# Summing the weights' row squares over the partitions on GpSimd instead of TensorE, in a tower of patch embedding, attention and mixture of experts

## The chip, the cores and the metric

One NeuronCore of one Trainium2 chip. The metric is the time of one execution on the device, in microseconds (us); less is better. Engines: PE is TensorE (PEld its weight loads), DVE is VectorE, ACT is ScalarE, POOL is GpSimd, SP is SyncE, which issues most DMAs.

## What is computed

64 images of 3 x 96 x 96 are cut into 36 patches each, so there are 2304 tokens of width C = 192. Per image:

```python
h = x @ W + b                                   # patch embedding
h = layernorm(h + attention(h))                 # 12 heads of 16; diagonal scores scaled by 1 - temperature
h = layernorm(h + ffn(h))
# ffn: one shared expert over all tokens, and 8 routed experts, two per token
# score = sqrt(softplus(h @ gate_w)); top 2; their scores, normalised, weight the experts' outputs
# expert(x) = (silu(min(x @ W1, 10)) * clip(x @ W3, -10, 10)) @ W2,  inner width 768
```

The part that the change touches is not in the reference. The kernel keeps the weights of the nine experts (the shared one and eight routed) as pairs of 16-bit numbers, a high part and a rest, and before it splits an expert's weights it scales them by a power of two that is found from the sum of the squares of all of them. That sum is what is computed in another way after the change.

## The kernel before, in words

The work has three stages.

**Attention groups.** The images go in GROUPS = 8 groups of eight, g = 0 to 7; groups 1 to 6 are a hardware loop on PE and DVE, groups 2 to 6 on POOL and ACT. In each, PE computes for half h = 0, 1 of the images `scores(g, h)` (L526), between whose small matmuls it puts the patch embedding of group g+1 (L487); then `probsT(g, 0)` (L544, transposes of the normalised probabilities), `project(g+1, 0)` (L502), `heads(g, 0)` (L562), `probsT(g, 1)`, `project(g+1, 1)`, `heads(g, 1)`, `values(g+1)` (L513) and `proj(g)` (L574, L577). The router of the group before (L586, L595) lies between. Each engine runs its instructions in program order, so this order is fixed. DVE masks the scores, takes their maximum and subtracts it (`mask_max`, L930 to L938), ACT takes the exponential (L767), DVE sums and inverts (`sums`, L943, L945), and POOL multiplies by the inverse: `normalise(g, 0)` and `normalise(g, 1)`, L1396. `probsT(g, h)` on PE waits for `normalise(g, h)` on POOL.

POOL's own order in a group is `normalise(g, 0)`, `normalise(g, 1)`, `scores_sqrt(g-1)` (L1403, a power of one half for the router), `rstd(g)` (L1412, a power of minus one half for the layernorm, which waits for DVE's L975), and `h0b_out(g+1)` (L1387, four TENSOR_SCALARs that add the bias of the projection to the next group's tokens). The next group begins with `normalise(g+1, 0)`.

**One expert's weights per group.** While group g runs, expert g's weights are split. SP has loaded them to `stage` in two parts (L357, L361). ACT's `weights_squares(g)` (L807) squares both parts with a sum along each row, so `wsq` holds 128 x 2 numbers; this is the end of ACT's group g-1. `weights_sum(g, wtotal)` on PE (L603) multiplies a 128 x 128 matrix of ones with the two columns of `wsq`, so each of the 128 rows of one PSUM column gets the total. It stands inside `scores(g, 0)`, behind the 14th of its 16 small matmuls. DVE's `weights_scale(g)` (L1061 to L1071, behind `mask_max(g, 0)`) makes the power of two from it in six small instructions, each of which waits for the one before. Then ACT writes the high parts (`weights_hi`, L800) and DVE the rests (`weights_lo_main` L1075, `weights_lo_tail` L1082), of which L1075 reads two SBUF tensors of 128 x 2688.

**Expert tiles.** Tiles of 128 tokens: tiles 0 to 11 with the shared expert, while the routing is worked out and POOL scatters the rows to the experts (L1438, 36 indirect DMAs); then 43 routed tiles; then tiles 12 to 17 with the shared expert, beside which POOL gathers the routed results (L1454, 36 indirect DMAs) and DVE combines them (L1324) and normalises (L1340). The ninth expert's weights (e = E = 8) are scaled among the first tiles: `weights_sum(E, wtotal_last)` in `D` of PE, in the step of tile COUNT_AT + 1 = 4, and `weights_scale(E)` on DVE before that step's `y_add`. POOL's order there is `scores_sqrt(7)`, a DMA of the last choices to DRAM (L1424), a DMA of all choices back (L1429), the 36 scatters, the 36 gathers with `final_rstd(0)` (L1445) behind the 32nd of them, and `final_rstd(1)` and `(2)` at the end. `final_norm(0)` on DVE (L1340) waits for `final_rstd(0)`, and DVE's later `combine`s are queued behind it.

Of the kernel before, what the change touches and what calls it, by code (L numbers as in the profile page):

```python
# [28 lines left out]
ALU = mybir.AluOpType  # L29
# [25 lines left out]
E, I = 8, 768  # L55
# [48 lines left out]
def build_program(nc, xT, params, consts, w_all, out, xbuf, dbuf, ybuf, rbuf):  # L104
# [8 lines left out]
    with ctx:  # L113
# [5 lines left out]
        wsq = sb("wsq", [128, 2])  # L119
        wstat = sb("wstat", [128, 4])  # L120
# [5 lines left out]
        ones = sb("ones", [128, 128])  # L126
# [81 lines left out]

        wtotal = bank[5][:, 500:501]
        wtotal_last = bank[6][:, 256:257]  # L210
# [132 lines left out]
        COUNT_AT = 3  # L343
# [131 lines left out]
        def _(pe):  # L475
# [41 lines left out]
            def scores(g, h, between=None):  # L517
                if h == 0:
                    pe.wait_ge(s_q, g * 2 + 2)
                    pe.wait_ge(s_k, g * 2 + 2)  # L520
                n = 0
                for tp in range(2):
                    for b in range(4):
                        for j in range(2):
                            im, at = h * 4 + b, (tp * 4 + b) * N
                            m = pe.matmul(bank[4 + 2 * h + j][0:ROWS, at:at + N],  # L526
                                          qblk[64 * j:64 * j + 48, tp, im, :],
                                          kT[64 * j:64 * j + 48, tp, im * N:(im + 1) * N], start=True, stop=True)
                            n += 1
                            if n == 16:  # L530
                                m.then_inc(s_S, 1)
                            if h == 0 and n == 14:
                                weights_sum(g, wtotal)
                            if between and n in EMBED_AFTER:
                                between(EMBED_AFTER.index(n))
# [64 lines left out]
            def weights_sum(e, o):  # L600
                pe.wait_ge(s_wm, e * 2 + 2)
                for part in range(2):
                    m = pe.matmul(o, ones[:, :], wsq[:, part:part + 1], start=(part == 0), stop=(part == 1),  # L603
                                  skip_group_check=True)
                m.then_inc(s_wM, 1)

# [49 lines left out]
            def D(i, off, summing=False):  # L656
# [3 lines left out]
                if summing:  # L660
                    weights_sum(E, wtotal_last)
# [12 lines left out]
            def step(i, b, prev, cur, more=True, counting=False, summing=False):  # L674
# [8 lines left out]
                D(i - 1, prev, summing)  # L683
# [44 lines left out]
            for i in range(1, COUNT_AT + 2):  # L728
                step(i, i % 2, shared, shared, counting=(i == COUNT_AT), summing=(i == COUNT_AT + 1))
# [185 lines left out]
        def _(dve):  # L915
# [142 lines left out]
            def weights_scale(e, total):  # L1058

                dve.wait_ge(s_wM, e + 1)  # L1060
                V.tensor_scalar(wstat[:, 0:1], total, 2.0 ** -120, None, ALU.max).then_inc(s_wst, 1)  # L1061
                dve.wait_ge(s_wst, e * 4 + 1)
                V.tensor_scalar(wstat[:, 1:2].bitcast(I32), wstat[:, 0:1].bitcast(I32), 1, 0x3F800000,
                                ALU.logical_shift_right, ALU.bitwise_and).then_inc(s_wst, 1)
                dve.wait_ge(s_wst, e * 4 + 2)
                V.tensor_scalar(wstat[:, 2:3], wstat[:, 1:2], 2.0 ** 64, None, ALU.mult).then_inc(s_wst, 1)
                dve.wait_ge(s_wst, e * 4 + 3)
                V.tensor_copy(rscale[:, bass.ds(e, 1)], wstat[:, 2:3])
                V.reciprocal(wstat[:, 3:4], wstat[:, 2:3]).then_inc(s_wst, 1)
                dve.wait_ge(s_wst, e * 4 + 4)  # L1070
# [22 lines left out]
            def group(g, start=False, last=False):  # L1093
# [7 lines left out]
                weights_scale(g, wtotal)  # L1101
# [179 lines left out]
            for i in range(3, STRAIGHT):  # L1281
# [4 lines left out]
                if i == COUNT_AT:  # L1286
                    both_choices()
                    positions()
                if i == COUNT_AT + 1:
                    dve.wait_ge(s_yd, i)  # L1290
                    weights_scale(E, wtotal_last)
                y_add(i - 1, i - 1)
                if i == COUNT_AT + 2:
# [77 lines left out]
        def _(pool):  # L1371
# [26 lines left out]

            def scores_sqrt(g):
# [6 lines left out]
            def group(g, start=False, last=False):  # L1406
# [6 lines left out]
                if not last:  # L1413
                    h0b_out(g + 1)

            h0b_out(0)
            group(0, start=True)
            group(1)
            with pool.Fori(2, GROUPS - 1) as g:
# [10 lines left out]
                         rbuf.rearrange("(k p) n -> p k n", p=XT)).then_inc(s_rin, 16)  # L1430

# [117 lines left out]
```

## Time and profile before

| what | value |
|---|---|
| median of 3 runs | 743.23 us (737.01 to 748.81) |
| profiled execution, its own time | 737.01 us |
| its span in the profile | 735.2 us |
| mean granted clock of TensorE | 0.898 |
| busy share PE, PEld, DVE, ACT, POOL | 88, 65, 65, 44, 25% |
| attention groups | up to about 317 us of the span |
| first tiles and routing | about 317 to 396 us |
| routed tiles | about 396 to 667 us |
| last tiles, combination, output | about 667 to 735 us |

The span is the profile's time from the first to the last instruction; 1.8 us of the execution's own time lie around it. Busy shares are means over stages with different limits. An engine's idle time is put down to what ended it: `[7.33 <-DVE arena L945]` behind a row says that the engine sat idle for 7.33 us ahead of it and that DVE's instruction of line 945 ended that. L12 is line 12 of the kernel; a group of rows xN is N instructions merged. Instructions of a sequencer alone are listed under PEq, POOLq and so on, and do not count as busy.

### The profile page before, as it was taken

The page shows a single profiled execution, that of the slowest core. Times are in us where ns is not written, and L with a number is a line of the kernel's source. Part 1 is how long each engine was busy: PE and PEld are TensorE (multiplying, and loading weights), DVE is VectorE, ACT ScalarE, POOL GpSimd, SP SyncE. Part 2 cuts the span into 40 slices and gives each one's busy share as a digit, 9 for nine tenths or more (in the row PEclk, how much of TensorE's full clock was granted, in tenths as well). Part 3 has the DMA queues.
Part 4 walks back from the last instruction along what each step waited for, and adds up shares of the span by engine and source line. Part 5 has one row for each costly group of instructions (what it writes and reads, how often), then busy time and mean ns, then how long its engine had stood idle before and what let it go on. Part 6 is the DMA issues. An engine that isn't in the chain of part 4 may idle for free.

```text
span 735.2 us, 15889 instructions
## 1 busy us (share of the span) xinstructions
PE 644.6 (88%) x4798; PEld 477.1 (65%) x4799; DVE 477.9 (65%) x1116; ACT 320.1 (44%) x564; POOL 184.5 (25%) x153
## 2 busy tenths in 40 slices
PE   4999899999999998798786999999999999999800
PEld 2657586767676778666564777777777777777600
DVE  0264747676757577678794766666666666667936
ACT  0343635364545446274522444454544444445300
POOL 1121242424242424423873000000000000004771
PEclk9959878989698967599998999999999999999965
DMA  6132332433333324252222111111111111112233
GB/s 259 54 101 79 124 93 79 138 120 97 123 94 123 94 75 109 83 163 58 83 84 60 28 39 37 37 37 43 37 43 38 38 37 37 37 37 70 76 85 92
DMA packets 51383, 57.85 MB, mean 79 GB/s; under 512 B 14544, under 2 KB 47728, under 8 KB 50080
## 3 DMA queue, kind: packets, MB, share of 16 engines
q1 hardware_dynamic: 47792, 50.22, 22.6%
q0 software_dynamic: 3568, 7.33, 3.4%
q8 instruction: 13, 0.21, 0.1%
q14 instruction: 10, 0.08, 0.0%
HBM read 41.78 MB, written 15.75 MB: 78 GB/s over the span
## 4 chain that ended last, share of the span: by engine, by line
PE 60%; POOL 15%; issue 13%; DVE 8%; DMA 2%; ACT 1%; POOLq 0%; SPq 0%; DVEq 0%; ACTq 0%
PE bank L643 21%; PE bank L664 9%; PE bank L487 7%; POOL dbuf L1438 5%; PE bank L653 5%; POOL stage L1454 4%; PE bank L526 4%; PE bank L502 3%; POOL arena L1396 2%; PE bank L513 2%; POOL rout L1403 2%; PE bank L574 2%; PE bank L562 2%; PE bank L631 1%; PE bank L544 1%
## 5 line engine op out<-in xcount | busy, mean ns | idle before, releaser
L643 PE MATMUL bank<-W,arena 128*128 (+1 forms) x1220 | 212.8, 331 | 0.0
L643 PEld LDWEIGHTS bank<-W,arena 128*128 128x128 f16 x1220 | 121.0, 99 | 74.8 <-issue 4.8
L664 PE MATMUL bank<-W,arena 128*128 (+1 forms) x1098 | 102.0, 248 | 8.6 <-DVE arena L1133 8.6
L1454 POOL DMA_INDIRECT stage<-ybuf,pos x36 | 36.1, 1002 | 286.1 <-DMA ybuf<-arena 275.6
L664 PEld LDWEIGHTS bank<-W,arena 128*128 128x128 f16 x1098 | 93.1, 99 | 17.3 <-DVE arena L1133 10.2
L1133 DVE SCALAR_TENSOR_TENSOR arena<-bank,sct,arena 128x384 f16<-128x384 f32 x86 | 49.1, 613 | 73.6 <-ACT arena L853 73.6
L487 PE MATMUL bank<-arena,par 128*96 128x288 f32 x192 | 71.8, 468 | 10.5 <-DMA con<-consts 10.1
L1147 DVE SCALAR_TENSOR_TENSOR arena<-arena 128x384 f32<-128x384 f32 x122 | 68.2, 559 | 4.2
L847 ACT ACTIVATE arena<-bank,sct 128x384 f32<-128x384 f32 x86 | 49.9, 580 | 43.2 <-PE bank L643 41.6
L1396 POOL TENSOR_TENSOR arena<-arena 108x576 f32<-108x576 f32 x16 | 40.4, 2527 | 112.6 <-DVE arena L945 112.6
L526 PEld LDWEIGHTS bank<-arena 48*108 48x108 f32 x512 | 41.4, 181 | 38.5 <-issue 37.0
L653 PE MATMUL bank<-con,arena 128*128 128x128 f32 x366 | 54.3, 281 | 12.7 <-issue 7.9
L1142 DVE TENSOR_SCALAR arena<-bank,sct 128x384 f32<-128x384 f32 x86 | 58.2, 677 | 9.2 <-PE bank L643 9.0
L502 PE MATMUL bank<-arena,par 96*112 96x288 f32 x128 | 53.6, 588 | 0.6 <-ACT arena L751 0.6
L526 PE MATMUL bank<-arena 48*108 48x36 f32 x512 | 53.7, 279 | 0.0
L653 PEld LDWEIGHTS bank<-con,arena 128*128 128x128 f32 x366 | 39.3, 141 | 21.6 <-DVE arena L1147 19.2
L860 ACT ACTIVATE arena<-bank,sct 128x192 f32<-128x192 f32 x43 | 18.1, 421 | 77.9 <-PE bank L664 77.9
L853 ACT ACTIVATE arena<-bank,sct 128x384 f16<-128x384 f32 x86 | 45.2, 576 | 12.0 <-PE bank L653 12.0
L930 DVE TENSOR_TENSOR arena<-bank,arena 108x288 f32<-108x288 f32 x32 | 13.1, 450 | 55.0 <-PE bank L526 55.0
L1403 POOL TENSOR_TENSOR rout<-rl,phalf 96x24 f32<-96x24 f32 x8 | 33.5, 4186 | 60.9 <-DVE rl L1026 60.9
L1438 POOL DMA_INDIRECT dbuf<-arena,pos x36 | 39.2, 1088 | 19.7 <-issue 10.7
L502 PEld LDWEIGHTS bank<-arena,par 96*112 96x112 f32 x128 | 32.9, 270 | 14.7 <-issue 11.5
(146 smaller groups left out, 890.5 us busy)
## 6 DMA issues: line engine op xcount, KB each, us to landing
stage<-w_all SPq DMA_DIRECT2D x9, 1344.0 KB, 6.0
arena<-xT SPq DMA_DIRECT2D x8, 864.0 KB, 4.7
stage<-w_all SPq DMA_DIRECT2D x9, 768.0 KB, 5.1
arena<-dbuf SPq DMA_DIRECT2D x43, 96.0 KB, 1.9
ybuf<-arena SPq DMA_DIRECT2D x43, 96.0 KB, 1.6
dbuf<-arena SPq DMA_DIRECT2D x6, 672.0 KB, 6.4
xbuf<-arena SPq DMA_DIRECT2D x8, 216.0 KB, 2.3
arena<-xbuf SPq DMA_DIRECT2D x18, 96.0 KB, 2.0
```

The source lines that it names most:

```text
L487: m = pe.matmul(bank[mt][0:HC, 0:GT], wtok[:, c, mt * HC:(mt + 1) * HC], xin[:, c, :], start=(c == 0), stop=(c == KI - 1))
L502: m = pe.matmul(bank[b0 + tp][0:RT, 0:GT], w[0:HC, c, tp, :], hT[:, c, :, 0:N], start=(c == 0), stop=(c == 1))
L526: m = pe.matmul(bank[4 + 2 * h + j][0:ROWS, at:at + N], qblk[64 * j:64 * j + 48, tp, im, :], kT[64 * j:64 * j + 48, tp, im * N:(im + 1) * ...
L643: m = pe.matmul(bank[2 * k + n][:, 0:I // 2], xT16[:, b, lo, tail, :], W16[:, bass.ds(off + at + col, I // 2)], start=(z == 0), stop=(z == ...
L653: m = pe.transpose(bank[4 + q][:, c * XT:(c + 1) * XT], hh[:, ic * 128:(ic + 1) * 128], ident)
L664: m = pe.matmul(bank[6][:, 0:C], hhT[:, lo, ic, :], W16[:, bass.ds(off + at + ic * C, C)], start=(ic == 0 and z == 0), stop=(ic == IC - 1 ...
L847: AC.activation(sg[:, n * (I // 2):(n + 1) * (I // 2)], bank[n][:, 0:I // 2], ACT.Silu, scale=col).then_inc(s_sg, 1)
L1142: V.tensor_scalar(up[:, part], bank[2 + n][:, 0:I // 2], hi, lo, ALU.min, ALU.max).then_inc(s_up, 1)
L1147: V.scalar_tensor_tensor(out=hh[:, part], in0=sg[:, part], scalar=SILU_LIMIT, in1=up[:, part], op0=ALU.min, op1=ALU.mult).then_inc(s_h, 1)
L1396: PO.tensor_tensor(s, s, ssum[:, h, :].rearrange("p (s o) -> p s o", o=1).to_broadcast([ROWS, 16, N]), ALU.mult).then_inc(s_pn, 1)
L1438: PO.indirect_dma_start(dbuf[:, :], bass.IndirectOffsetOnAxis(ap=pos[:, c, k:k + 1], axis=0), h1[:, k, :], None).then_inc(s_scat, 16)
L1454: PO.indirect_dma_start(fin[:, k % FS, c, :], None, ybuf[:, :], bass.IndirectOffsetOnAxis(ap=pos[:, c, k:k + 1], axis=0)).then_inc(s_f[k % ...
```

## The change

PE's `weights_sum` goes, with the two PSUM columns for its result and the place in `scores` and `D` where it stood. POOL gets a `weights_sum(e)` that calls `partition_all_reduce` with add on `wsq` (128 x 2) into a new tile `wsum` (128 x 2): each of its rows gets both column totals. In POOL's program it stands between `rstd(g)` and `h0b_out(g+1)` for expert g+1, behind `h0b_out(0)` for expert 0, and behind the DMA of L1429, ahead of the scatters, for the last expert. DVE's `weights_scale` has one instruction more, which adds the two totals, and reads SBUF instead of PSUM; for the last expert it comes behind `y_add` instead of ahead of it, and the wait for `s_yd` that stood before it is dropped. The tile `ones` shrinks to one column.

```diff
-        ones = sb("ones", [128, 128])
+        wsum = sb("wsum", [128, 2])
+        ones = sb("ones", [128, 1])
...
-        wtotal = bank[5][:, 500:501]
-        wtotal_last = bank[6][:, 256:257]
...
@@ scores, on PE
-                            if h == 0 and n == 14:
-                                weights_sum(g, wtotal)
...
-            def weights_sum(e, o):
-                pe.wait_ge(s_wm, e * 2 + 2)
-                for part in range(2):
-                    m = pe.matmul(o, ones[:, :], wsq[:, part:part + 1], start=(part == 0), stop=(part == 1),
-                                  skip_group_check=True)
-                m.then_inc(s_wM, 1)
...
@@ D, on PE
-                if summing:
-                    weights_sum(E, wtotal_last)
...
@@ on DVE
-            def weights_scale(e, total):
+            def weights_scale(e):
                 dve.wait_ge(s_wM, e + 1)
-                V.tensor_scalar(wstat[:, 0:1], total, 2.0 ** -120, None, ALU.max).then_inc(s_wst, 1)
-                dve.wait_ge(s_wst, e * 4 + 1)
+                V.tensor_tensor(wstat[:, 0:1], wsum[:, 0:1], wsum[:, 1:2], ALU.add).then_inc(s_wst, 1)
+                dve.wait_ge(s_wst, e * 5 + 1)
+                V.tensor_scalar(wstat[:, 0:1], wstat[:, 0:1], 2.0 ** -120, None, ALU.max).then_inc(s_wst, 1)
+                dve.wait_ge(s_wst, e * 5 + 2)
...
@@ on DVE, the straight tiles
+                y_add(i - 1, i - 1)
                 if i == COUNT_AT + 1:
-                    dve.wait_ge(s_yd, i)
-                    weights_scale(E, wtotal_last)
-                y_add(i - 1, i - 1)
-                if i == COUNT_AT + 2:
+                    weights_scale(E)
+                elif i == COUNT_AT + 2:
                     weights_lo_main(E)
...
@@ on POOL
+            def weights_sum(e):
+                wait_apart(pool, s_wm, e * 2 + 2)
+                PO.partition_all_reduce(wsum[:, :], wsq[:, :], 128, bass.bass_isa.ReduceOp.add).then_inc(s_wM, 1)
...
                 PO.tensor_tensor(rstd, veps, mhalf[0:TM, 0:GTILES], ALU.pow).then_inc(s_rstd, 1)
                 if not last:
+                    weights_sum(g + 1)
                     h0b_out(g + 1)
 
             h0b_out(0)
+            weights_sum(0)
             group(0, start=True)
...
                          rbuf.rearrange("(k p) n -> p k n", p=XT)).then_inc(s_rin, 16)
+            weights_sum(E)
```

## Rows read from the trace of the kernel before

**Rows 1.** The page: busy us (share of the span) and instructions of each engine.

```profile
PE 644.6 (88%) x4798; PEld 477.1 (65%) x4799; DVE 477.9 (65%) x1116; ACT 320.1 (44%) x564; POOL 184.5 (25%) x153
```

**Rows 2.** The chain of waits around the 14th matmul of scores(4, 0): start, us.

```profile
178.62 0.54 PE bank L603 x4
```

**Rows 3.** Timeline, group 3's end and group 4: start us, us, engine, line.

```profile
174.16 0.19 ACT L807 ACTIVATION_READ_ACCUMULATOR W<-stage 128x1 f32 x1
174.20 0.85 POOL L1412 TENSOR_TENSOR arena<-arena,mhalf 96x3 f32<-96x3 f32 x1 [1.80 <-DVE arena L975]
175.04 2.50 POOL L1387 TENSOR_SCALAR arena<-arena,par 96x144 f32<-96x144 f32 x4
182.78 0.15 DVE L1061 TENSOR_SCALAR wstat<-bank 128x1 f32<-128x1 f32 x1
184.87 1.16 POOL L1396 TENSOR_TENSOR arena<-arena 108x576 f32<-108x576 f32 x1 [7.33 <-DVE arena L945]
189.36 1.67 PE L544 MATMUL bank<-con,arena 108*128 108x108 f32 x8 [0.54 <-ACT rl L788]
191.94 3.02 DVE L1075 SCALAR_TENSOR_TENSOR W<-stage,wscale,W 128x2688 f32 x1
192.02 3.94 POOL L1396 TENSOR_TENSOR arena<-arena 108x576 f32<-108x576 f32 x1 [6.00 <-DVE arena L945]
```

**Rows 4.** The line of h0b_out, all its instructions: ns min/median/max, first and last start.

```profile
L1387 POOL TENSOR_SCALAR arena<-arena,par x32: 632/636/665, 19.2 to 285.4; 96x144 f32<-96x144 f32 x32
L1387 POOLq MODIFY_POOL_CONFIG  x2: 3/6/8, 2.6 to 2.6; - x2
```

**Rows 5.** Timeline, the start of the kernel on POOL.

```profile
2.50 0.11 POOL L1375 MEMSET mhalf<- 128x24 f32 x1
19.17 2.52 POOL L1387 TENSOR_SCALAR arena<-arena,par 96x144 f32<-96x144 f32 x4 [16.56 <-ACT arena L751]
37.99 1.16 POOL L1396 TENSOR_TENSOR arena<-arena 108x576 f32<-108x576 f32 x1 [16.30 <-DVE arena L945]
```

**Rows 6.** DMA issues: KB each, median us from issue to landing.

```profile
par<-params SPq DMA_DIRECT2D x1, 1424.0 KB, 6.3
con<-consts SPq DMA_DIRECT2D x1, 247.5 KB, 8.4
```

**Rows 7.** Timeline, other groups: their rstd on POOL and their PE waits.

```profile
64.83 0.88 POOL L1412 TENSOR_TENSOR arena<-arena,mhalf 96x3 f32<-96x3 f32 x1 [12.72 <-DVE arena L975]
80.31 0.93 PE L544 MATMUL bank<-con,arena 108*128 108x108 f32 x8 [0.54 <-ACT rl L788]
87.06 1.67 PE L544 MATMUL bank<-con,arena 108*128 108x108 f32 x8 [2.56 <-POOL arena L1396]
104.53 0.85 POOL L1412 TENSOR_TENSOR arena<-arena,mhalf 96x3 f32<-96x3 f32 x1 [6.48 <-DVE arena L975]
161.27 1.52 PE L544 MATMUL bank<-con,arena 108*128 108x108 f32 x8 [0.88 <-POOL arena L1396]
211.02 0.85 POOL L1412 TENSOR_TENSOR arena<-arena,mhalf 96x3 f32<-96x3 f32 x1 [2.47 <-DVE arena L975]
282.69 0.85 POOL L1412 TENSOR_TENSOR arena<-arena,mhalf 96x3 f32<-96x3 f32 x1 [2.48 <-DVE arena L975]
292.04 1.70 PE L544 MATMUL bank<-con,arena 108*128 108x108 f32 x8 [0.49 <-ACT rl L788]
298.00 1.67 PE L544 MATMUL bank<-con,arena 108*128 108x108 f32 x8 [1.10 <-POOL arena L1396]
```

**Rows 8.** Timeline, POOL ahead of the scatters.

```profile
333.95 1.29 POOL L1429 DMA_DIRECT2D par<-rbuf  x1 [1.71 <-DMA rbuf<-rout]
344.22 1.07 POOL L1438 DMA_INDIRECT dbuf<-arena,pos  x1 [8.98 <-DVE pos L1231]
```

**Rows 9.** Timeline, the gathers and final_rstd(0).

```profile
710.93 1.38 POOL L1445 TENSOR_TENSOR frs<-fve,mhalf 128x6 f32<-128x6 f32 x1
712.34 2.08 DVE L1340 TENSOR_SCALAR arena<-arena,fmv,frs 128x192 f32<-128x192 f32 x6 [11.16 <-POOL frs L1445]
```

More of the change, by code:

```diff
@@ L654, in H, with D @@
                     m.then_inc(s_hd, 1)
-            def D(i, off, summing=False):
+            def D(i, off):
                 pe.wait_ge(s_hlo, i * 2 + 2)
@@ L672, in expert_of, with step @@
                 return pe.value_load(tile_w[0:1, bass.ds(i - SH1, 1)], min_val=0, max_val=E * WF)
-            def step(i, b, prev, cur, more=True, counting=False, summing=False):
+            def step(i, b, prev, cur, more=True, counting=False):
                 prev, cur = prev(i - 1), cur(i)
@@ L682, in step @@
                     counts(i)
-                D(i - 1, prev, summing)
+                D(i - 1, prev)
             pe.wait_ge(s_par, 32)
@@ L728, in _ @@
             for i in range(1, COUNT_AT + 2):
-                step(i, i % 2, shared, shared, counting=(i == COUNT_AT), summing=(i == COUNT_AT + 1))
+                step(i, i % 2, shared, shared, counting=(i == COUNT_AT))
             tiles_from(pe, COUNT_AT + 2, SH1, lambda i, b: step(i, b, shared, shared))
@@ L1055, in choice @@
                 assert n[0] == ROUTE_G
-            def weights_scale(e, total):
+            def weights_scale(e):
                 dve.wait_ge(s_wM, e + 1)
-                V.tensor_scalar(wstat[:, 0:1], total, 2.0 ** -120, None, ALU.max).then_inc(s_wst, 1)
-                dve.wait_ge(s_wst, e * 4 + 1)
+                V.tensor_tensor(wstat[:, 0:1], wsum[:, 0:1], wsum[:, 1:2], ALU.add).then_inc(s_wst, 1)
+                dve.wait_ge(s_wst, e * 5 + 1)
+                V.tensor_scalar(wstat[:, 0:1], wstat[:, 0:1], 2.0 ** -120, None, ALU.max).then_inc(s_wst, 1)
+                dve.wait_ge(s_wst, e * 5 + 2)
                 V.tensor_scalar(wstat[:, 1:2].bitcast(I32), wstat[:, 0:1].bitcast(I32), 1, 0x3F800000,
                                 ALU.logical_shift_right, ALU.bitwise_and).then_inc(s_wst, 1)
-                dve.wait_ge(s_wst, e * 4 + 2)
+                dve.wait_ge(s_wst, e * 5 + 3)
                 V.tensor_scalar(wstat[:, 2:3], wstat[:, 1:2], 2.0 ** 64, None, ALU.mult).then_inc(s_wst, 1)
-                dve.wait_ge(s_wst, e * 4 + 3)
+                dve.wait_ge(s_wst, e * 5 + 4)
                 V.tensor_copy(rscale[:, bass.ds(e, 1)], wstat[:, 2:3])
                 V.reciprocal(wstat[:, 3:4], wstat[:, 2:3]).then_inc(s_wst, 1)
-                dve.wait_ge(s_wst, e * 4 + 4)
+                dve.wait_ge(s_wst, e * 5 + 5)
                 V.tensor_scalar(wscale[:, 0:1], wstat[:, 3:4], WS, None, ALU.mult).then_inc(s_ws, 1)
@@ L1100, in group @@
                 mask_max(g, 0)
-                weights_scale(g, wtotal)
+                weights_scale(g)
                 sums(g, 0)
```

## Prediction

> **What bounds the kernel now.** The page comes first [rows 1]: PE is busy for 88% of the span, POOL for 25%. By these shares work moved from PE to POOL looks free. But a share is a mean over stages, so the second view is the timeline of one attention group [rows 3]. There PE goes through a fixed order, and POOL stands in it: after `rstd` at 174.20 (this group's end) POOL does `h0b_out` (2.50), then waits 7.33 for DVE and does `normalise(0)` at 184.87, and PE's first transposes of its result come at 189.36, released by ACT (the router's logits), not by POOL. So from the start of `rstd` to those transposes pass 15.16 us, and POOL is not what ends them. The second `normalise` (192.02) is often late: PE waited for POOL 2.56, 0.88 and 1.10 us there [rows 7]. The third view is the chain of waits: it holds the four small matmuls of `weights_sum` with 0.54 us in a group [rows 2]. The fourth is the line of `h0b_out` [rows 4], which has a pair of instructions that count as no work: MODIFY_POOL_CONFIG x2, at 2.6 us, on POOL's queue, behind the MEMSETs and ahead of the first TENSOR_SCALAR. They are the only two of the run. I read them as POOL fetching the code for its arithmetic instructions, once, since after that it needs nothing else until the end.
>
> **The change part by part.**
>
> *PE loses its sums.* 0.54 us in each of eight groups, on the chain [rows 2]: -4.3 us, if nothing else is late at the transposes. The ninth, among the tiles, lies beside POOL's scatters and is worth 0.
>
> *DVE gains one small instruction.* Six of 0.15 us become seven; one step of the wait chain is some 0.2. It lies ahead of `sums(0)`, whose product waits on POOL anyway: 0. The addition's order and the later place of the last `weights_scale` (behind one `y_add`) are also 0: the weights of that expert are first used in routed tiles that start fifty us later. `ones` in one column saves part of a MEMSET: 0. The SP queue and the loads are not moved.
>
> *POOL gains nine all-reduces of 2 columns.* The trace has none. Bounds: 0.1 (a MEMSET [rows 5]) and 3.94 us (POOL's product of 108 x 576 beside a busy DVE [rows 3]). It is 128 x 2 numbers; the nearest is the smallest arithmetic instruction of that queue, 0.64 [rows 4]. I take 0.6. Its input is ready: ACT's squares end at 174.35, before `rstd` ends at 175.05 [rows 3].
>
> *Its code.* This decides. If the all-reduce is not in the code that TENSOR_SCALAR and TENSOR_TENSOR use, a MODIFY_POOL_CONFIG pair must stand ahead of each all-reduce and another ahead of the next TENSOR_SCALAR or TENSOR_TENSOR. In the group loop that is two changes of code per group, each time round: `rstd`, change, all-reduce, change, `h0b_out`, `normalise(0)`. I hold this for very likely: the one pair in the trace [rows 4] shows that the arithmetic is not resident by itself, and a reduction across partitions is a different kind of code from what streams along them. What a pair costs the trace doesn't show, as the instructions take 3 to 8 ns and the fetch is hidden: POOL idled until 19.17 for ACT. Bounds: 0 and 16.6 us (2.6 to 19.2 [rows 4, 5]). Between these I go by what else was read from DRAM in the same three microseconds: 6.3 and 8.4 us [rows 6], mean 7.3. I take 7.3 for each.
>
> The Trainium skill ("GPSIMD Engine Reference", section 2.1 Instruction dispatch) says the first call of a freshly loaded kernel also pays an instruction-memory load of about 6 us (5.95), with no visible instruction for it. No run here shows that price yet; the trace agrees with it so far that its pair fits into 16.6 us. By 5.95 a pair the kernel would come out near 765 (estimate from that page), since then POOL is hardly late in the middle groups.
>
> *One middle group*, counted from the start of `rstd` [rows 3]: 0.85 + 7.3 + 0.6 + 7.3 + 2.50 = 18.55, where `normalise(0)` can start, instead of 10.67. That is 192.75 on the clock of group 4. The DVE's long L1075 starts at 191.94 (0.5 earlier without PE's sums: 191.4) and ends 3.02 later, 194.4. The second `normalise` of before started 0.08 us behind the start of L1075 and took 3.94 instead of 1.16, so it ended 1.0 us behind it. The first one now meets the same: it ends at 195.4, PE's transposes start at 195.55 instead of 189.36. Delay: 6.2 us. The total for `weights_scale` comes at 174.20 + 0.85 + 7.3 + 0.6 = 182.95, against 182.78 of before: nothing.
>
> The Trainium skill ("GPSIMD Engine Reference", section 8 Key points) has the rule behind that: GpSimd shares its SBUF interfaces with VectorE and contends with DVE instructions that have two SBUF inputs, as L1075 has. The trace agrees: 3.94 against 1.16 us [rows 3]. Without it this group's delay would be 4.7 instead of 6.2.
>
> All that follows in the group hangs on these transposes, and the next `rstd` moves with them. So the delay is paid in each group. The middle groups take 36.82 (174.20 to 211.02) or, three of five, 2 us less; five from 104.53 to 282.69 are 178.2 [rows 3, 7]. The shorter ones have the wait of 0.88 for the second `normalise` and the faster clock. PE will now idle for some 7 us ahead of the transposes, and after an idle stretch it is slower: eight transposes took 0.93 with 0.54 idle ahead of them, and 1.67 behind 2.56 [rows 7], as at the granted level of 1.2 GHz instead of 2.4. I take 36.82 for all: 5 x (36.82 + 6.2) = 215.1, so **+36.9**.
>
> *From group 0 to 1*: `rstd` at 64.83, transposes at 80.31, 15.48 between. 21.35 now, +5.9, less the 2.56 that PE waited later for the second `normalise`, which comes right behind the first now: **+3.3**. *From group 6 to 7* nothing is embedded and only 9.35 us pass (282.69 to 292.04). Then 18.55 + 1.16 + 0.14 = 19.85: +10.5, less 1.10: **+9.4**.
>
> *Expert 0*: 7.3 + 0.6 + 7.3 = 15.2 us in POOL's idle time of 16.30 [rows 5]: 0; if ACT's squares come late in it, 1 or 2, with PE still busy. *The last expert*: POOL is free at 333.95 + 1.29 = 335.24, the all-reduce ends at 343.1, the scatters start at 344.22 when DVE has the positions [rows 8]: 0. Here cover is thin: 1.1 us; above 8.4 a pair, the excess delays all 36 scatters, and the routed tiles wait for these.
>
> *The tail.* Scatters and gathers need no arithmetic code, so the change back stands ahead of the first TENSOR_TENSOR after them: `final_rstd(0)` at 710.93, between gathers that run back to back, with DVE waiting 11.16 us for it and four gathers and all later combines behind it [rows 9]. No cover at all: **+7.3**.
>
> **Sum**: 36.9 + 3.3 + 9.4 + 7.3 = 56.9; -0.5 for PE's sum in group 0, the only one that still counts: +56.4. Against the profiled execution (735.2 span and 1.8 around it, 737.0) that is 793.4. The three runs have a median 6 us higher, 743.2, by which it would be 799.6. I take 795.
>
> **Rivals.**
>
> *Same code, no pair.* If the all-reduce is in the code already loaded, POOL's 0.6 us lies in its 7.33 of idle time and PE's 4.3 us are gained: 737.0 - 4.3 = 733, or 739 from the median. For it: only two MODIFY_POOL_CONFIGs in 735 us [rows 4]. Against: that this kernel never asked for another kind. This is the case on the other side. It decides through one place, the 15.16 us: POOL needs 5.25 of them without the pairs, so 9.9 are free, and up to 4.9 us a pair (4.6 with PE's 0.54 gone) the middle groups lose nothing. At 2 us a pair only the tail would pay (+2) and the total is still under 743.
>
> *Short pairs*, 5 to 6.5 us. At 6: `normalise(0)` starts at +15.95, before L1075 does, and ends at +17.1; delay 2.1 to 2.6. 5 x 2.3 = 12, up to 6 for the clock, +6.8 for groups 6 to 7, +6 tail: 25 to 31, so 762 to 774 (from the run or the median). For it: the 7.3 is from a stretch in which SP loaded everything at once [rows 6]; a pair in the loop stands where it loads little.
>
> *Long pairs*, 10 us. `normalise(0)` ends at +25.1: delay 10.1, so 5 x 10.1 + 6 = 56.5, +7.2, +14.8, +10, and +1.6 at the scatters: 90, so 827 to 833. For it: SP's loads of weights and routing run beside the pair at 335.
>
> *PE is what is relieved*: POOL's waits hidden, more than 2% faster. It would take 15 us, and the removed work is 5. Hardly possible.
>
> **How the numbers follow.** Forecast (6.5 to 9 us a pair, 775 to 810): 0.56. Short pairs: 0.20. Long: 0.13. No pair or hidden: 0.09. Faster by over 2%: 0.02. The 2% are about what a measurement of this kernel can tell from no change (15 us; its three runs spread 12). Short pairs end under 758 in a tenth of the cases. So faster 0.02, same 0.11, slower 0.87. The range leaves out the no-pair case and half of the long one, and takes in most of the short: 757 to 828.
>
> **What would show it.** MODIFY_POOL_CONFIG at two lines, 38 of them (one pair at the start, two for each sum); POOL's gap from the end of `rstd` to `h0b_out` about 15 us; `normalise(0)` at 18.5 behind `rstd` and taking some 3 us; PE's transposes released by POOL, with some 7 us of idle time; rstd-to-rstd 43 us; the granted clock lower in all groups; scatters where they were relative to the positions; a gap of 7 ahead of `final_rstd(0)`. Wrong, if the pair is absent, or if the all-reduce itself takes several us, or if the gap ahead of `h0b_out` is under 10.

## The result, and the profile of the changed kernel

Before 745.83 us (median of 4 runs, 737.01 to 748.81), after 771.69 us (767.3 to 772.91); the ratio is 1.04 with an interval of 1.030 to 1.050, so the changed kernel is slower. All ratios here leave out executions that ran disturbed, so one can differ from the quotient of the medians beside it.

The page of after, busy time and the chain that ended last:

```profile
span 762.7 us, 15902 instructions
PE 625.1 (82%) x4762; PEld 463.4 (61%) x4763; DVE 480.6 (63%) x1125; ACT 321.7 (42%) x564; POOL 189.1 (25%) x162
PE 47%; issue 27%; POOL 14%; DVE 6%; ACT 2%; DMA 2%; POOLq 1%; SPq 0%; DVEq 0%; ACTq 0%
```

And the chain that ended last in before:

```profile
PE 60%; POOL 15%; issue 13%; DVE 8%; DMA 2%; ACT 1%; POOLq 0%; SPq 0%; DVEq 0%; ACTq 0%
```

PE fell from 88% to 82% of the span [rows 1], and POOL stayed at 25%: its new time counts as no work. It shows in the chain as "issue", time in which an engine waited for nothing that the profile shows: 27%, where it was 13%. The line of the all-reduce, all its instructions, and two lines of the waits by engine, line and releaser (total us, times, longest). L1390 is the all-reduce and L1376 is `h0b_out`:

```profile
L1390 POOLq MODIFY_POOL_CONFIG  x18: 8/8/37, 21.4 to 353.7; - x18
L1390 POOL PARTITION_ALL_REDUCE wsum<-wsq x9: 405/406/409, 30.1 to 359.7; - x9
...
POOL arena L1376 <- issue: 48.9, 7, 7.2
POOL wsum L1390 <- issue: 48.1, 8, 6.4
```

With the pairs at `h0b_out` (L1376, x16), `normalise` (x2) and `final_rstd` (x2) these are 38 instructions, 19 pairs, where before had one pair [rows 4]. An all-reduce takes 0.41 us. Ahead of eight of the nine POOL sits idle for 5.75 to 6.4 us with no releaser, and ahead of what follows for 6.7 to 7.2. Below, a pair means this pair of MODIFY_POOL_CONFIG instructions together with the idle time behind it. One middle group of after, merged from the timelines of POOL, ACT, PE and DVE; it answers to [rows 3]. L1385 is `normalise`, and L1065 is the long instruction of DVE that was L1075 in before:

```profile
179.52 0.85 POOL L1405 TENSOR_TENSOR arena<-arena,mhalf 96x3 f32<-96x3 f32 x1 [1.87 <-DVE arena L962]
186.12 0.41 POOL L1390 PARTITION_ALL_REDUCE wsum<-wsq  x1 [5.75 <-issue]
187.26 0.15 DVE L1049 TENSOR_TENSOR wstat<-wsum 128x1 f32<-128x1 f32 x1
193.24 2.77 POOL L1376 TENSOR_SCALAR arena<-arena,par 96x144 f32<-96x144 f32 x4 [6.71 <-issue]
195.97 1.15 POOL L1385 TENSOR_TENSOR arena<-arena 108x576 f32<-108x576 f32 x1
196.12 0.89 ACT L738 ACTIVATE arena<-bank,par 96x288 f32<-96x288 f32 x2 [4.87 <-POOL arena L1376]
196.97 0.18 ACT L775 COPY rl<-bank 96x24 f32<-96x24 f32 x1
197.25 0.67 ACT L754 ACTIVATE arena<-arena 108x576 f32<-108x576 f32 x1
197.40 1.67 PE L540 MATMUL bank<-con,arena 108*128 108x108 f32 x8 [4.09 <-ACT rl L775]
198.98 3.02 DVE L1065 SCALAR_TENSOR_TENSOR W<-stage,wscale,W 128x2688 f32 x1
199.06 3.94 POOL L1385 TENSOR_TENSOR arena<-arena 108x576 f32<-108x576 f32 x1 [1.94 <-DVE arena L932]
216.87 0.85 POOL L1405 TENSOR_TENSOR arena<-arena,mhalf 96x3 f32<-96x3 f32 x1 [1.87 <-DVE arena L962]
```

From the start of `rstd` to PE's transposes (L540) pass 17.88 us, where it was 15.16: 2.7 more. `h0b_out` starts 13.72 behind `rstd` and ends at 196.01. It holds ACT: its `hT_out` (L738) overwrites the tokens that `h0b_out` reads, waits for it, and sits idle 4.87 us. The logits' copies (L775) are queued behind it, and they are what PE waits for. POOL's own path is as long: `normalise(0)` ends at 197.12, the copies at 197.15. ACT's second exponential (L754) comes behind the copies, DVE's sums behind that, and only then L1065: at 198.98, 1.9 us after the end of `normalise(0)`.

The groups by windows, columns as on the page with the granted clock third from the right; first two of after, then two of before:

```profile
97.90:141.90 44.00, 38.88 (x244) 28.89 (x243) 24.19 (x67) 17.11 (x26) 13.60 (x10) 0.73 0.29 91
...
179.50:216.90 37.40, 31.64 (x246) 23.05 (x243) 25.12 (x67) 18.18 (x29) 13.33 (x10) 0.91 0.35 107
```

```profile
139.40:174.20 34.80, 33.38 (x248) 24.64 (x247) 24.16 (x66) 17.54 (x28) 12.59 (x9) 0.90 0.38 115
174.20:211.00 36.80, 36.26 (x249) 26.47 (x247) 24.23 (x66) 17.53 (x28) 12.62 (x8) 0.81 0.36 108
```

In after the groups up to 6 take 37.2 to 38.0 us at a granted clock of 0.91, but for one that took 44.0 at 0.73. In before three of the five middle groups take 34.8 or 34.9 at 0.90 and two 36.8 at 0.81. These clocks are means over a group: a lower one says that more of it ran at the lower of TensorE's two levels, 1.2 instead of 2.4 GHz. The group 6 to 7 and the tail (for [rows 7] and [rows 9]):

```profile
306.64 4.21 POOL L1376 TENSOR_SCALAR arena<-arena,par 96x144 f32<-96x144 f32 x4 [7.23 <-issue]
312.11 1.68 PE L540 MATMUL bank<-con,arena 108*128 108x108 f32 x8 [11.32 <-POOL arena L1385]
...
730.84 0.95 POOL L1450 DMA_INDIRECT stage<-ybuf,pos  x1 [0.30 <-issue]
738.75 1.37 POOL L1441 TENSOR_TENSOR frs<-fve,mhalf 128x6 f32<-128x6 f32 x1 [6.96 <-issue]
740.15 1.83 DVE L1329 TENSOR_SCALAR arena<-arena,fmv,frs 128x192 f32<-128x192 f32 x6 [18.11 <-POOL frs L1441]
```

The profiled spans differ by 27.5 us. By the starts of `rstd` and of the indirect DMAs they split into: up to the first `rstd` -4.4; group 0 to 1 -2.2; the five middle groups +16.1 (194.3 against 178.2); 6 to 7 +8.6 (38.4 against 29.7); to the first scatter +1.6; to the first gather +1.2; from there to the end +6.6. The two gains at the front go with the granted clock: 0.88 and 0.75 from 20 to 40 and from 40 to 64 us in before, 1.00 and 0.86 in after, and then 0.83 against 0.91 for group 0 to 1.

### The profile page after: what moved, and what is told of

Same layout as the page of the kernel before. It is cut to its first block, busy times and chain, and to the rows that moved or that the text cites. A ratio compares the mean times of both kernels' runs of the same rounds, so it can differ in the third digit from the quotient of the medians.

```text
span 762.7 us, 15902 instructions
## 1 busy us (share of the span) xinstructions
PE 625.1 (82%) x4762; PEld 463.4 (61%) x4763; DVE 480.6 (63%) x1125; ACT 321.7 (42%) x564; POOL 189.1 (25%) x162
## 4 chain that ended last, share of the span: by engine, by line
PE 47%; issue 27%; POOL 14%; DVE 6%; ACT 2%; DMA 2%; POOLq 1%; SPq 0%; DVEq 0%; ACTq 0%
PE bank L632 20%; PE bank L651 9%; POOL dbuf L1434 5%; PE bank L642 5%; POOL stage L1450 4%; PE bank L500 4%; POOL arena L1376 3%; PE bank L485 2%; PE bank L540 2%; PE bank L558 2%; PE bank L620 1%; DMA con<-consts 1%; DVE arena L910 1%; POOL arena L1385 1%; DVE arena L948 1%
## 5 line engine op out<-in xcount | busy, mean ns | idle before, releaser
L485 PE MATMUL bank<-arena,par 128*96 128x288 f32 x192 | 69.0, 452 | 10.5 <-DMA con<-consts 10.1
L524 PEld LDWEIGHTS bank<-arena 48*108 48x108 f32 x512 | 38.3, 176 | 36.5 <-issue 35.0
L540 PE MATMUL bank<-con,arena 108*128 108x108 f32 x128 | 22.5, 343 | 41.5 <-ACT rl L775 23.1
L642 PEld LDWEIGHTS bank<-con,arena 128*128 128x128 f32 x366 | 39.7, 142 | 22.8 <-DVE arena L1137 20.0
L840 ACT ACTIVATE arena<-bank,sct 128x384 f16<-128x384 f32 x86 | 45.3, 577 | 12.5 <-PE bank L642 12.4
L524 PE MATMUL bank<-arena 48*108 48x36 f32 x512 | 49.6, 274 | 0.0
L500 PE MATMUL bank<-arena,par 96*112 96x288 f32 x128 | 45.4, 514 | 0.6 <-ACT arena L738 0.6
L540 PEld LDWEIGHTS bank<-con,arena 108*128 108x128 f32 x128 | 18.2, 193 | 43.4 <-issue 42.6
L1385 POOL TENSOR_TENSOR arena<-arena 108x576 f32<-108x576 f32 x16 | 37.7, 2361 | 23.3 <-DVE arena L932 23.3
```

The source lines that it names most:

```text
L485: m = pe.matmul(bank[mt][0:HC, 0:GT], wtok[:, c, mt * HC:(mt + 1) * HC], xin[:, c, :], start=(c == 0), stop=(c == KI - 1))
L500: m = pe.matmul(bank[b0 + tp][0:RT, 0:GT], w[0:HC, c, tp, :], hT[:, c, :, 0:N], start=(c == 0), stop=(c == 1))
L524: m = pe.matmul(bank[4 + 2 * h + j][0:ROWS, at:at + N], qblk[64 * j:64 * j + 48, tp, im, :], kT[64 * j:64 * j + 48, tp, im * N:(im + 1) * ...
L540: m = pe.transpose(bank[2 + pair][:, (tp * 2 + j) * ROWS:(tp * 2 + j + 1) * ROWS], src, ident[0:ROWS, 0:ROWS])
L642: m = pe.transpose(bank[4 + q][:, c * XT:(c + 1) * XT], hh[:, ic * 128:(ic + 1) * 128], ident)
```

## The experiments

Each ran beside the kernel before, in three sets (1 to 4; 5 to 8; 9 to 11 with the repetition of 1), each on another chip; the medians of before were 740.67, 739.98 and 742.09 us. A difference of medians across two sets is therefore looser than one within a set: the changed kernel itself had 771.69 once and 759.29 in the third set. In the expectations the theory C is that the time goes to the pairs, that is to the change of POOL's code; rivals have letters of their own.

**1. The all-reduce replaced by an instruction of the loaded code (e1_copy).** In the changed kernel, same place and same waits. It leaves out the sum over the partitions: each row of `wsum` gets twice its own squares. The rival P says that the place in POOL's order costs, not the code.

```diff
-                PO.partition_all_reduce(wsum[:, :], wsq[:, :], 128, bass.bass_isa.ReduceOp.add).then_inc(s_wM, 1)
+                PO.tensor_tensor(wsum[:, :], wsq[:, :], wsq[:, :], ALU.add).then_inc(s_wM, 1)
```

> Theory C (code): what costs is the MODIFY_POOL_CONFIG pair on each side of every all-reduce. This kernel is the changed one with POOL's all-reduce replaced by a TENSOR_TENSOR that adds wsq to itself, so the sum over the partitions is left out; place, waits and consumers stay. C expects one pair in the whole run, the rstd-to-h0b_out gap back under 1 us, and 745.8 - 4.3 (PE's sums stay gone) = 741, ratio 0.99 to 1.00. Rival P (place): what costs is POOL's new place in the chain (its wait for ACT's squares, DVE waiting on POOL). P expects 772 as after the change, ratio 1.03 to 1.04.

Measured 725.93 us, ratio 0.984 (0.975 to 0.993). One pair is left, at the start, and in the timeline `h0b_out` follows the sum with no gap:

```profile
168.11 0.85 POOL L1405 TENSOR_TENSOR arena<-arena,mhalf 96x3 f32<-96x3 f32 x1 [1.90 <-DVE arena L962]
168.93 0.19 POOL L1390 TENSOR_TENSOR wsum<-wsq 128x2 f32<-128x2 f32 x1
169.10 2.52 POOL L1376 TENSOR_SCALAR arena<-arena,par 96x144 f32<-96x144 f32 x4
```

P falls: the place costs nothing. But it is not 741: the median is 15 us under that of before (12 by the ratio), and the longest execution, 726.43, is shorter than the shortest of before, 731.84. Something that the change removes was worth more than the 0.5 us that the prediction gave it, and than the 4.3 of this expectation. The repetition (e1_again, in the third set) gave 722.97, 0.977 (0.972 to 0.982).

> e1 once more, as the floor for e9 on the same chip and to see whether 0.984 repeats: 0.98 to 0.99 by theory L (middle groups of 34.2 at a clock of 0.90); 0.994 (4.3 of 740 us) if the first result was luck of the clock.

**2. The kernel before, with all-reduces that nothing reads (e2_beside).** PE's sums stay; POOL does an all-reduce of constants at each of the nine places.

```diff
+            def beside():
+                PO.partition_all_reduce(wsum[:, :], mhalf[:, 0:2], 128, bass.bass_isa.ReduceOp.add)
...
                 if not last:
+                    beside()
                     h0b_out(g + 1)
...
             h0b_out(0)
+            beside()
...
+            beside()
             for q in range(3):
                 pool.wait_ge(s_h1in[q], 16)
```

> The kernel before, PE's sums kept, with an all-reduce of 128 x 2 constants on POOL at the nine places of the change; nobody waits for it and it waits for nobody. C expects 19 pairs, the two gaps of 6 and 7 us around each all-reduce, and the whole cost of the change: 772 plus what PE's sums were worth (0 to 4), so 770 to 778, ratio 1.03 to 1.045. P expects 746, ratio 1.00, since no data passes through POOL.

Measured 788.64 us, ratio 1.073 (1.063 to 1.083), more than the whole change costs and above the 770 to 778 expected. So no reader is needed for the loss; it lies in POOL's queue. That it is above the changed kernel, by 17 us against its first measurement and 29 against the later one, has the same sign as the gain of experiment 1: with PE's sums kept, its groups take 40.5 to 47.5 us at a granted clock of 0.60 to 0.79. POOL's gaps in one of them are 6.02 and 7.77 us.

**3. Only the last expert's sum on POOL (e3_last)**, the eight others on PE as before.

```diff
+                            if h == 0 and n == 14:
+                                weights_sum(g, wtotal)
...
                 if not last:
-                    weights_sum(g + 1)
                     h0b_out(g + 1)
             h0b_out(0)
-            weights_sum(0)
```

> Groups' sums on PE as before, only the last expert's sum on POOL. C expects three pairs, none of which shows but the one ahead of final_rstd(0), 7 us between the gathers: 753, ratio 1.01. P expects 746 (1.00) as the scatters start with the positions either way.

Measured 748.09 us, ratio 1.017 (1.009 to 1.026), by the medians 7.4 us over before. The all-reduce at 341.79 is hidden: POOL waits another 2.05 us behind it for DVE's positions before the first scatter. The change back is not:

```profile
710.85 0.94 POOL L1458 DMA_INDIRECT stage<-ybuf,pos  x1 [0.30 <-issue]
719.12 1.37 POOL L1449 TENSOR_TENSOR frs<-fve,mhalf 128x6 f32<-128x6 f32 x1 [7.33 <-issue]
```

**4. Only the last expert's sum back on PE (e4_groups)**, as one matmul of two columns in `D` of tile 4; DVE adds the columns from PSUM.

```diff
+                if summing:
+                    pe.wait_ge(s_wm, E * 2 + 2)
+                    pe.matmul(wtotal_last, ones[:, :], wsq[:, :], start=True, stop=True,
+                              skip_group_check=True).then_inc(s_wM, 1)
...
-            weights_sum(E)
```

> The changed kernel with only the last expert's sum back on PE. C expects 17 pairs, no gap ahead of final_rstd(0), and 772 - 7 = 765, ratio 1.025 to 1.03; e3's and e4's costs add up to that of the change within 3 us. P expects 772 less nothing, as the last sum is beside other work.

Measured 756.55 us, ratio 1.025 (1.014 to 1.036). From the first gather to the end it took 65.6 us, as before (65.5), against 72.2 of after. The rest of the loss stays in the groups. The median is 8 us under the 765 expected, but the costs of experiments 3 and 4 (7.4 and 15.9 us) add up to 23.3, within 3 of the 25.9 of the change.

**5. The change back moved to where POOL waits (e5_early).** In the changed kernel, one TENSOR_TENSOR of constants that nothing reads, between the scatters and the gathers.

```diff
+            PO.tensor_tensor(early[:, :], mhalf[:, 0:2], mhalf[:, 0:2], ALU.add)
             pool.wait_ge(s_wlo, 2 * (E + 1))
```

> The changed kernel with one TENSOR_TENSOR of 128 x 2 constants more on POOL, behind the scatters and ahead of the wait of the gathers, where POOL idles for 277 us. Theory C: the pair that leads back moves there, the gap of 7 us ahead of final_rstd(0) goes, and the last tile's gathers to the end take 52 instead of 59 us: 772 - 7 = 765. Rival: the gap ahead of final_rstd(0) has another cause (gathers still being written out), and the time stays 772.

Measured 753.19 us (10 runs), ratio 1.022 (1.016 to 1.029). The 6.9 us lie at 411 now, in the 277 us in which POOL waits anyway. The median is 12 us under the 765 expected (see experiment 9). The line of the new instruction, and the timeline of the tail:

```profile
L1444 POOLq MODIFY_POOL_CONFIG  x2: 32/32/32, 411.1 to 411.1; - x2
...
  issue: 6.9, 1
...
727.37 0.94 POOL L1452 DMA_INDIRECT stage<-ybuf,pos  x1 [0.30 <-issue]
728.32 1.40 POOL L1442 TENSOR_TENSOR frs<-fve,mhalf 128x6 f32<-128x6 f32 x1
```

First gather to end: 65.3 us. So the term of the tail is real, and needs no other algorithm, only one instruction placed well.

**6. `h0b_out` ahead of the all-reduce (e6_h0b_first).** The rival A says: the delay reaches PE through ACT's wait for `h0b_out`, and goes if that is first.

```diff
                 if not last:
-                    weights_sum(g + 1)
                     h0b_out(g + 1)
+                    weights_sum(g + 1)
```

> The changed kernel with h0b_out(g+1) ahead of the all-reduce of expert g+1 instead of behind it. After the change two paths end at PE's first transposes within half a us of each other: POOL's h0b_out, ACT's hT_out that waits for it, and ACT's copy of the logits queued behind; and POOL's normalise(0). Here the first is free by 13 us and the second is as long as before (both pairs lie ahead of normalise(0) still), and weights_scale gets its total 2.5 us later, some 1.5 us late. Theory C: the pairs bind by either path, transposes at rstd + 17.7 instead of 17.9, 766 to 774. Rival A: ACT's wait for h0b_out is what binds alone, then transposes come at rstd + 15 and the time is 755.

Measured 764.51 us (5 runs, 761.58 to 776.88), ratio 1.031 (1.023 to 1.038). Rival A, with its 755, falls: order alone gives nothing back beyond what two measurements of the changed kernel differ by. The second change of code then stands ahead of `normalise(0)` instead. In some groups the transposes come 18.15 us behind `rstd`. In others happens what the prediction had for the changed kernel; one of these, from the only profile, that of the longest of the five executions (776.88 us), merged as above:

```profile
222.32 0.85 POOL L1405 TENSOR_TENSOR arena<-arena,mhalf 96x3 f32<-96x3 f32 x1 [5.92 <-DVE arena L962]
231.52 0.41 POOL L1390 PARTITION_ALL_REDUCE wsum<-wsq  x1 [5.82 <-issue]
235.86 0.87 ACT L738 ACTIVATE arena<-bank,par 96x288 f32<-96x288 f32 x2
239.21 3.02 DVE L1065 SCALAR_TENSOR_TENSOR W<-stage,wscale,W 128x2688 f32 x1
239.50 4.86 POOL L1385 TENSOR_TENSOR arena<-arena 108x576 f32<-108x576 f32 x2 [7.58 <-DVE arena L932]
243.39 1.67 PE L540 MATMUL bank<-con,arena 108*128 108x108 f32 x8 [7.28 <-POOL arena L1385]
```

ACT no longer waits, so DVE's L1065 starts 0.29 us ahead of `normalise(0)`, which runs beside it and ends late. The transposes come at +21.07; the prediction had 21.35. In other groups of this run POOL is the first by a little, and then it is DVE's instruction that takes longer (3.75 instead of 3.02) while `normalise(0)` keeps its 1.14:

```profile
195.97 1.14 POOL L1385 TENSOR_TENSOR arena<-arena 108x576 f32<-108x576 f32 x1 [6.80 <-issue]
196.18 3.75 DVE L1065 SCALAR_TENSOR_TENSOR W<-stage,wscale,W 128x2688 f32 x1
```

**7. A second all-reduce in each group (e7_twice)**, behind `h0b_out`, of constants.

```diff
                     weights_sum(g + 1)
                     h0b_out(g + 1)
+                    PO.partition_all_reduce(again[:, :], mhalf[:, 0:2], 128, bass.bass_isa.ReduceOp.add)
```

> The changed kernel with a second all-reduce (of constants, no reader) behind h0b_out, so four changes of code per group instead of two. Theory C: 6.0 + 0.4 + 6.9 = 13.3 us more in seven groups, none of them covered: rstd-to-rstd 50.7, and 772 + 93 = 865, plus or minus 10 for the clock. Rival P (place): 0.4 us in each of seven groups, 775.

Measured 873.32 us, ratio 1.176 (1.166 to 1.185): once there is no cover, two further changes of code in a group cost their full 13 us and more. The groups up to 6 took 53.3 to 55.8 us, 16 to 18 above the 37.5 of after, and the last 52.2, 14 above its 38.4.

**8. PE's sums as mere work (e10_pe_idle_sums).** Experiment 1 raised the question of what its 15 us are. L: PE's small matmuls as work cost them. R: it is the rest of the edit (the wait for ACT's squares, the result in SBUF). To e1_copy the same matmuls are added in the same place, on constants, waiting for nothing and read by nothing.

```diff
+                            if h == 0 and n == 14:
+                                for part in range(2):
+                                    pe.matmul(wtotal, ones[:, :], mhalf[:, part:part + 1], start=(part == 0),
+                                              stop=(part == 1), skip_group_check=True)
```

> e1 with PE's sums kept as work without a reader (of constants), at their old place: what were they worth? e1 beat the kernel before by 12 to 18 us, where 0.54 us in eight groups are 4.3. Theory L (level): the four small matmuls, or the 0.6 us that they add to a group, decide in which groups PE's clock falls for the whole run of transposes, projections and heads; so PE's work alone brings back 741, with groups of 36.8 us at a granted clock of 0.81 among those of 34.8. Rival R (route): the gain came from the route of the total, POOL and SBUF instead of PE and PSUM; then the time is 730.

Measured 748.62 us (4 runs, 742.02 to 761.42). They spread too much for an interval and lie 8.6 above before by the medians, where L had 741; but the shortest is 15.6 above the longest of e1_copy, which ran in another set. R, with its 730, falls. The matmuls themselves are 4.8 us of PE's time; the line, then two windows of e10_pe_idle_sums:

```profile
L534 PE MATMUL bank<-mhalf,ones 128*128 128x1 f32 x32 | 4.8, 255 | 0.0
...
141.10:182.40 41.30, 39.10 (x250) 27.56 (x247) 24.21 (x67) 18.23 (x29) 12.80 (x9) 0.75 0.33 97
182.40:217.50 35.10, 33.68 (x250) 24.68 (x247) 24.29 (x67) 17.55 (x27) 12.84 (x10) 0.90 0.37 114
```

And e1_copy:

```profile
168.10:202.30 34.20, 32.80 (x246) 23.23 (x243) 24.22 (x67) 17.57 (x27) 12.80 (x9) 0.90 0.39 117
```

At the same clock a group costs 35.1 with them and 34.2 without. Six groups up to 6 took 226.8 against 209.0 us in the two profiles: of these 17.8 some 5 (6 x 0.9) are the matmuls. Some 12 go with the level: three groups at 0.75 or 0.83 took 39.3 to 41.3 us, where e1_copy has one (37.5, at 0.82). The other profiles without pairs fit: the same six groups take 213.4 to 226.8 us in the four kernels with sums on PE (before, e3_last, e8_one_matmul, e10_pe_idle_sums) and 205.5 to 209.0 in the three without.

**9. The changed kernel once more (after_again).**

> The changed kernel once more, beside the three others on one chip, since runs on other chips gave ratios of 1.02 for kernels that the profile puts only 7 us below it. Theory C with the tail's 6.9 us alone: ratio to before 1.03 to 1.035, as e5's and e4's (1.022, 1.025) plus 0.009. If it is 1.04 again, 5 us are open between it and e5.

Measured 759.29 us, ratio 1.025 (1.016 to 1.034). In its profile none of the groups up to 6 has the lower clock: 37.3 to 37.9 us at 0.91, so the five middle groups cost +9.6 instead of +16.1 us. It is under the 1.03 to 1.035 expected. The measured size of the change is thus 2.5 to 4%; the two profiles differ by 6.5 us in the middle groups, through the one at the lower level, and what made the rest of the 12 us between the medians is not shown; and 753.19 of e5_early and 756.55 of e4_groups are 6.1 and 2.7 below it, not 18 and 15.

**10. PE's sum as one matmul of two columns (e8_one_matmul)**, in the kernel before; DVE's first instruction adds the columns.

```diff
-                for part in range(2):
-                    m = pe.matmul(o, ones[:, :], wsq[:, part:part + 1], start=(part == 0), stop=(part == 1),
-                                  skip_group_check=True)
-                m.then_inc(s_wM, 1)
+                pe.matmul(o, ones[:, :], wsq[:, :], start=True, stop=True, skip_group_check=True).then_inc(s_wM, 1)
```

> The kernel before with PE's sum as one matmul over both columns (two small matmul records instead of four) and the addition of the two totals in DVE's first instruction. By the chain alone 0.27 us less in each of eight groups, -2 us, ratio 0.997. Theory L (the sums' work or their time shifts when PE's clock falls) leaves the side open: with all middle groups at a granted clock of 0.90 it would be -6 to -10 (0.99), with more low ones +6.

Measured 736.38 us (12 runs), ratio 1.004 (0.999 to 1.009): no difference that can be told. By the medians it is 5.7 us shorter, inside the spread of before (730.26 to 749.49). With half the matmuls there are still groups at a clock of 0.74 (40.0 us).

**11. The sum on POOL without a change of code (e9_reduce_dma).** A TENSOR_REDUCE over partitions and columns to one number, and a DMA issued by POOL that broadcasts it to the 128 rows. Nothing of the sum is left out.

```diff
-                PO.partition_all_reduce(wsum[:, :], wsq[:, :], 128, bass.bass_isa.ReduceOp.add).then_inc(s_wM, 1)
+                PO.tensor_reduce(wone[:, :], wsq[:, :], AX.XYZWC, ALU.add).then_inc(s_w1, 1)
+                wait_apart(pool, s_w1, e + 1)
+                PO.dma_start(wsum[:, 0:1], wone[:, :].to_broadcast([1, 128])).then_inc(s_wM, 16)
```

> The whole sum on POOL without another code: a TENSOR_REDUCE over columns and partitions to one number, and a DMA from POOL's queue that writes it to 128 partitions; weights_scale is as before but reads SBUF. If that reduce is in the code of TENSOR_TENSOR (theory C's hope), there is one MODIFY_POOL_CONFIG pair; reduce 0.5, DMA issue 1.0 and landing 2 us end 4.5 us behind rstd's start, 3 before DVE wants the total, and the time is e1's, ratio 0.98 to 0.99, the first exact version that beats the kernel before. If it brings pairs, or the landing takes over 6 us, it is at 1.0 or above.

Measured 724.53 us (6 runs), ratio 0.978 (0.972 to 0.984): the version that beats both kernels; its longest execution, 729.5, is shorter than the shortest of the 17 of before, 730.26. Its timeline:

```profile
164.39 0.85 POOL L1407 TENSOR_TENSOR arena<-arena,mhalf 96x3 f32<-96x3 f32 x1 [1.79 <-DVE arena L964]
165.22 0.34 POOL L1390 CROSS_LANE_REDUCE wone<-wsq 128x1 f32<-128x2 f32 x1
166.13 0.63 POOL L1392 DMA_DIRECT2D wsum<-wone  x1 [0.57 <-POOL wone L1390]
166.80 2.51 POOL L1376 TENSOR_SCALAR arena<-arena,par 96x144 f32<-96x144 f32 x4
```

No gap ahead of the reduction or of `h0b_out`, and one pair in the whole run, at the start. The DMA lands 2.4 us after its issue, and DVE takes the total at 172.13.

## Why the prediction was right in its direction and too high in its size

The prediction had 795 us, 52 to 58 above the two figures for before that it used; measured were 771.69, 25.9 above. The direction and its cause hold, the size is about twice what came. That the time lies in the range is in part the width of the range: two steps failed, both towards too long.

**The code (the step that decides): right.** 38 instructions, at four lines and not at two as predicted, and without them the loss is gone (e1_copy, e9_reduce_dma). **A pair: somewhat too high.** 7.3 was taken for each; to the all-reduce it is 5.75 to 6.4, back 6.7 to 7.2 (7.9 at most, in e2_beside). The Trainium skill ("GPSIMD Engine Reference", section 2.1 Instruction dispatch) has about 6 us for a first call. The measured pairs lie on both sides of it, and here the price is paid at every alternation. The estimate from it, 765, was nearer than 795.

**The all-reduce: right**, 0.41 for 0.6. **DVE's extra instruction: right**, nothing late behind it in the group shown.

**A middle group: the step that failed.** The prediction had the transposes 6.2 us late, because `normalise(0)` would run beside L1065. They were 2.7 late. Of the 3.5 us between, 2.1 are the shorter pairs: `normalise(0)` started at +16.45, not +18.55. The other 1.4 are the collision that did not come. The shorter pairs alone would nearly have avoided it, as `normalise(0)` ended at +17.6 and the prediction kept L1065 (L1075 in before) at +17.2. But by the order of the queues it wouldn't have come with pairs of 7.3 either; that is argued, no run has such pairs. The prediction left L1065 where it was in before; it hangs on ACT's second exponential, which is queued behind `hT_out`, and that waits for `h0b_out`. What delays `h0b_out` delays L1065 with it. Experiment 6 cuts that link, and there the predicted collision appears, at +21.07. What was right is the number for the collision; what was wrong is the assumption that DVE's work stays where it was in time. The signs that the prediction named for this step missed with it: `normalise(0)` took 1.15 us and not some 3, and the transposes were released by ACT, not by POOL.

**The clock of the groups: failed.** All groups were taken as 36.82, the length of one with the lower level in part of it, plus the delay, since PE would idle ahead of the transposes. PE did idle (4.09, not 7), and its eight transposes took 1.67 behind it, but most groups as a whole were at 0.91: 34.8 + 2.7 = 37.5 is what they took. In the group shown the clock was 0.81 from 192 to 197 us, 0.51 to 202 and 1.00 from then on. The group of 44.0 shows the other way: 0.50 from 116 to 135 us, behind the same kind of wait (5.12 us). What differs is how long the lower level stayed. The rows of before also have transposes of 1.67 and 1.70 us behind only 0.54 and 0.49 of idle time [rows 3, 7], so the idle time just ahead of them was not all that decided. Both steps together make +36.9 into +16.1 (+9.6 in after_again): 20.8 of the 28.9 us between the +56.4 of the sum and the +27.5 of the spans. With every group at the upper level on both sides it would be 5 x 2.7 = 13.5.

**Group 0 to 1**: +3.3 predicted, -2.2 measured. Before's was itself at 0.83 (39.7 us) and after's at 0.91: the same step, and so are the 4.4 us gained ahead of the first `rstd`. They are 9.9 more of the miss. **Group 6 to 7**: +9.4 predicted, +8.6 measured: right; nothing but POOL is on the path there, and no collision enters. **Expert 0 and the scatters**: 0 predicted; the pairs lie in waits as said (the all-reduce at 30.1; the last one ended 3.78 us before DVE's positions released the first scatter). **Tail**: +7.3 predicted, +6.6 measured, and e3_last, e4_groups and e5_early each show it alone.

**PE's sums: mis-sized, and by the largest factor.** They were given 0.54 us in a group and -0.5 in all. For a group at equal clock that is right (0.6 to 0.9). But the kernel without them is shorter by 15 us in e1_copy and 19 in its repetition, by the medians of one set (12 and 17 by the ratios). Across sets, where the comparison is looser, it is 23 from e10_pe_idle_sums to e1_copy. So the change holds a gain beside its loss: in the third set the pairs cost 759.3 - 723.0 = 36 us, of which the gain of 742.1 - 723.0 = 19 gave half back. At equal clock the sums are worth 3.6 to 5.4 us in six groups; the rest goes with the granted clock. Why some groups get the lower one stays open. e8_one_matmul, with half the matmuls, has it as well; e9_reduce_dma, with none, has one such group (37.2 us at 0.82), and e1_again has none; and the changed kernel has it in one profile and not in the next.

**The rivals.** *Same code* fell by the pairs, *PE is what is relieved* by the sign of the result, though its second half was true: without the pairs that side would have won. *Long pairs* fell by the row of 7.2. *Short pairs* came nearest, with +25 to +31 from 2.3 a group; 2.7 was measured, and 771.69 lies in its 762 to 774. It had 0.20, and the choice of 7.3 over it rested on two loads at the start [rows 6], where SP loads everything at once.

## What to carry to other kernels

Before an instruction goes to GpSimd, look for MODIFY_POOL_CONFIG in the traces: if it brings a pair with it, count two changes of code (here of 6 to 7 us each) for each time round, one to it and one back, and put them where POOL waits anyway. If a step on an engine is moved in time, follow every queue that it releases before a collision with another instruction is assumed; the other may move as well. And a small operation on a busy engine can be worth more than its own duration, as PE's sums were here: take it out alone and time it.

## What was not expected of the hardware

- CROSS_LANE_REDUCE over 128 x 2 takes 0.34 us and needs no change of code beside TENSOR_TENSOR and TENSOR_SCALAR; PARTITION_ALL_REDUCE takes 0.41 and needs one at both sides, in the groups of the changed kernel 12.5 to 13.2 us for the two.
- MODIFY_POOL_CONFIG instructions issue right behind the instruction before them (731.9, a gather started at 730.84), and the idle time that follows is as long in the tail (6.96) as in the groups (6.71).
- 4.8 us of small matmuls, spread over eight groups, came with more than their own time: at a granted clock of 0.90 a group takes 35.1 with and 34.2 without them, and with them three of six were at 0.75 or 0.83, without them one of six at 0.82 and, in the repetition, none.
- POOL's product of 108 x 576 and DVE's L1065, both with two SBUF inputs, delay whichever starts second. With DVE ahead by 0.08 us (group 4 of before and the group of after shown), POOL's took 3.94 instead of 1.15 and DVE's 3.02; with POOL ahead by 0.21 us (e6_h0b_first), POOL's took 1.14 and DVE's 3.75.
